# Layer 0's values loaded into block form, the order of loads, idle products in attention two, and a new order of the experts' tail

## The diff under test

- Layer 0's values are loaded head by head straight into their blocks (a third of the bytes), with the zeros written once at the start and the ones written by VectorE ahead of the scores; the mask is gone there. On SyncE this store and load come ahead of the loads of layer 1's weights and of everything else.
- Layer 0's first and second expert weights come next, then layer 1's weights. The zeros of the table of parts are written after the normed rows are stored.
- In layer 1, VectorE's half of the mask is done after the first unit's scores are shifted, not ahead of the scores.
- In attention of layer 1 each unit has two idle products ahead of the wait for its exponential and one ahead of the wait for its turned probabilities.
- In both tails the last second product comes ahead of both spreads of the last jobs; VectorE weights the second last job after it has made the places; the adds of the spread rows go bank by bank, and in layer 0 the statistics follow each.
- In layer 1 all four parts are read back by SyncE; before, ScalarE issued two of them.

```diff
--- before.py
+++ after.py
+BANKS_SPREAD = (SPREAD[0] + 2, SPREAD[0] + 2 + SPREAD[1] + 2)
...
+WARM_TURN, WARM_CONTEXT = 2, 1
...
-        def mask_values(eng, l, half, done):
-
-            eng.wait_ge(s_vld[l], 16 * 3)
+        def value_sums(eng, l, half):
+
             at, groups, n = value_block(l, half * NI // 2)
             wide = n + 3
-            into = [[groups * wide, NI // 2], [wide, groups]]
-            eng.tensor_tensor(view(vblk[:, 0:1], into + [[1, n]], at),
+            return eng.tensor_copy(view(vblk[:, 0:1], [[groups * wide, NI // 2], [wide, groups], [1, 3]], at + n),
+                                   view(cst("triple", TR), [[0, NI // 2], [0, groups], [1, 3]]))
+
+        def mask_values(eng, half, done):
+
+            value_sums(eng, 1, half)
+            eng.wait_ge(s_vld[1], 16 * 3)
+            at, groups, n = value_block(1, half * NI // 2)
+            wide = n + 3
+            eng.tensor_tensor(view(vblk[:, 0:1], [[groups * wide, NI // 2], [wide, groups], [1, n]], at),
                               view(vload[:], [[D, NI // 2], [n, groups], [1, n]], half * NI // 2 * D),
-                              view(cst(f"vhead{l}", TR), [[0, NI // 2], [n, groups], [1, n]]), ALU.mult)
-            eng.tensor_copy(view(vblk[:, 0:1], into + [[1, 3]], at + n),
-                            view(cst("triple", TR), [[0, NI // 2], [0, groups], [1, 3]])).then_inc(done[l], 1)
+                              view(cst("vhead1", TR), [[0, NI // 2], [n, groups], [1, n]]), ALU.mult).then_inc(done[1], 1)
 
...
-            for w, n in ((wq, "Wq"), (wk, "Wk"), (wv, "Wv"), (wo, "Wo")):
-                sp.dma_start(w[1][:], A["L1_attn_" + n].rearrange(chunked, p=CP)).then_inc(s_attw[1], 16)
...
                 sp.dma_start(value_dram[l].ap().rearrange("(t p) n -> p t n", p=128), vrow[:]).then_inc(s_vst[l], 16)
                 sp.wait_ge(s_vst[l], 16)
                 for r in range(3):
-                    by_image = bass.AP(value_dram[l], 0, [[D, L], [L * D, NI], [1, D]])
-                    sp.dma_start(vload[r * L:(r + 1) * L], by_image).then_inc(s_vld[l], 16)
+                    if l == 0:
+                        n = D // 3
+                        by_head = bass.AP(value_dram[0], n * r, [[D, L], [L * D, NI], [1, n]])
+                        sp.dma_start(view(vblk[r * L:(r + 1) * L, 0:1], [[D + 3, NI], [1, n]], n * r), by_head).then_inc(s_vld[0], 16)
+                    else:
+                        by_image = bass.AP(value_dram[1], 0, [[D, L], [L * D, NI], [1, D]])
+                        sp.dma_start(vload[r * L:(r + 1) * L], by_image).then_inc(s_vld[1], 16)
 
...
 
                 sp.wait_ge(s_xn, NT * (2 * l + 2))
                 sp.dma_start(rows_dram[l][1:, 0:D].rearrange("(t p) n -> p t n", p=128), xn[:]).then_inc(s_rows[l], 16)
+                if l == 0:
+                    blank_parts()
...
                 all_put(sp, l, more)
-                for k in range(0, CHOICES[l], 2):
+                for k in range(CHOICES[l]):
                     load_part(sp, l, k)
...
             values(0)
+            own_w1(0)
             own_w2(0)
-            blank_parts()
-            own_w1(0)
+            for w, n in ((wq, "Wq"), (wk, "Wk"), (wv, "Wv"), (wo, "Wo")):
+                sp.dma_start(w[1][:], A["L1_attn_" + n].rearrange(chunked, p=CP)).then_inc(s_attw[1], 16)
...
+            sp.dma_start(b2all[:], A["L1_ffn_b2"]).then_inc(s_rtw[1], 16)
+
             experts(0)
             values(1)
...
-            mask_values(pool, 0, 1, s_vp)
...
-            mask_values(pool, 1, 1, s_vp)
+            mask_values(pool, 1, s_vp)
...
-                if l:
-                    all_put(act, l, more)
-                    for k in range(1, CHOICES[l], 2):
-                        load_part(act, l, k)
                 act.wait_ge(s_tagged, l + 1)
                 act.wait_ge(s_yp[l], more * 2 + 4)
                 if SPREAD[l] == 2:
                     act.wait_ge(s_put[l][1], more * 16 + 16)
                 else:
-                    act.wait_ge(s_spread, SPREAD[0] + 1)
+                    act.wait_ge(s_spread, BANKS_SPREAD[0] + 1)
                 act.activation(yw[:, 1], ps[:, 4, D:2 * D], ACT.Identity, scale=hold[:, 1, 0:1], bias=zero_col[:]).then_inc(s_yw[l], 1)
...
-                ins = dve.memset(ps[:, bank, :], 0.0)
-            step(ins)
+                dve.memset(ps[:, bank, :], 0.0)
+            step(dve.memset(vblk[:, 0:NI * (D + 3)], 0.0))
...
-                if l:
-                    mask_values(dve, 1, 0, s_vv)
-                else:
+                if l == 0:
+                    value_sums(dve, 0, 0)
+                    value_sums(dve, 0, 1).then_inc(s_vv[0], 1)
...
-                    if u == 0 and l == 0:
-                        mask_values(dve, 0, 0, s_vv)
+                    if u == 0 and l:
+                        mask_values(dve, 0, s_vv)
...
-                weigh(more * 2 + 2, more + 1, 0, True)
                 place_slots(SPREAD[l] - 2, 0)
                 dve.wait_ge(s_tagged, l + 1)
                 place_slots(SPREAD[l] - 1, 1)
+                weigh(more * 2 + 2, more + 1, 0, True)
...
-                dve.wait_ge(s_spread, (SPREAD[0] if l else 0) + SPREAD[l])
-                for t in (0, 2):
-                    ins = dve.tensor_tensor(h[:, t:t + 2, :], spread_at(t, 2), h[:, t:t + 2, :], ALU.add)
+                for n, t in enumerate((0, 2, 4)):
+                    dve.wait_ge(s_spread, BANKS_SPREAD[l] - 2 + n)
+                    if t < 4:
+                        ins = dve.tensor_tensor(h[:, t:t + 2, :], spread_at(t, 2), h[:, t:t + 2, :], ALU.add)
+                    else:
+                        ins = dve.tensor_tensor(h[0:LAST, t, :], spread_at(t, 1, LAST)[:, 0], h[0:LAST, t, :], ALU.add)
                     if l:
                         ins.then_inc(s_hmoe, 1)
-                ins = dve.tensor_tensor(h[0:LAST, NT - 1, :], spread_at(NT - 1, 1, LAST)[:, 0], h[0:LAST, NT - 1, :], ALU.add)
-                if l:
-                    ins.then_inc(s_hmoe, 1)
-                else:
-                    step(ins)
-                    for t in range(NT):
-                        ins = dve.bn_stats(stats[:, t, :], h[:, t, :])
+                    else:
+                        step(ins)
+                        for r in range(t, min(t + 2, NT)):
+                            ins = dve.bn_stats(stats[:, r, :], h[:, r, :])
+                if l == 0:
                     step(ins)
...
                 def turn_probs(u):
-                    pe.wait_ge(s_ex[l], u + 1)
+                    if l == 0:
+                        pe.wait_ge(s_ex[l], u + 1)
                     if u >= 2:
                         pe.wait_ge(s_pt[l], u - 1)
+                    if l:
+                        keep_warm(2 + u % 2, WARM_TURN)
+                        pe.wait_ge(s_ex[l], u + 1)
                     for g in range(4):
                         ins = pe.transpose(ps[0:TR, 2 + u % 2, 128 * g:128 * g + 128], prob[:, u % 2, TR * g:TR * g + TR], ident)
                     ins.then_inc(s_ptp[l], 1)
 
                 def context(u):
-                    pe.wait_ge(s_pt[l], u + 1)
+                    if l == 0:
+                        pe.wait_ge(s_pt[l], u + 1)
                     if u == 0:
                         pe.wait_ge(s_vv[l], 1)
-                    if u == nu // 2:
-                        pe.wait_ge(s_vp[l], 1)
+                        if l == 0:
+                            pe.wait_ge(s_vld[0], 16 * 3)
+                    if u == nu // 2 and l:
+                        pe.wait_ge(s_vp[1], 1)
                     if l and u >= 2:
                         pe.wait_ge(s_cn[l], u - 1)
+                    if l:
+                        keep_warm(4 + u % 2, WARM_CONTEXT)
+                        pe.wait_ge(s_pt[l], u + 1)
...
                         ins = mm(spread_at(t, 1, rows)[:, 0], place[l][:, n, t, 0:rows], yw[:, s], n == 0 and t % 2 == 0, n == SPREAD[l] - 1)
-                    ins.then_inc(s_spread, 1)
+                        if t == NT - 1 or n == SPREAD[l] - 1 and t % 2:
+                            ins.then_inc(s_spread, 1)
...
                 turn_hidden(j + 1)
+                second(j + 1, more + 1, 1, True)
                 if SPREAD[l] == 2:
                     pe.wait_ge(s_idx[l], more * 2 + 5)
                 spread(SPREAD[l] - 2, j, 0)
-                second(j + 1, more + 1, 1, True)
                 spread(SPREAD[l] - 1, j + 1, 1)
 
```

More of the change, by code:

```diff
@@ L521, in experts @@
                 all_put(sp, l, more)
-                for k in range(0, CHOICES[l], 2):
+                for k in range(CHOICES[l]):
                     load_part(sp, l, k)
             values(0)
+            own_w1(0)
             own_w2(0)
-            blank_parts()
-            own_w1(0)
+            for w, n in ((wq, "Wq"), (wk, "Wk"), (wv, "Wv"), (wo, "Wo")):
+                sp.dma_start(w[1][:], A["L1_attn_" + n].rearrange(chunked, p=CP)).then_inc(s_attw[1], 16)
```

(16 more changed lines are left out.)

## The program it belongs to

```python
h = tok(x, tok_W, tok_b, pos_emb)                      # 576 x 192
h = h + attn0(layernorm(h), ...)                       # 3 heads, decay, group norm
h = h + ffn0(layernorm(h), router_w, wi, wo)           # top 1 of 8 experts, relu
h = h + attn1(layernorm(h), ..., rel_emb)              # 12 heads, relative positions
h = h + ffn1(layernorm(h), Wg, bg, Wge, bge, W1, b1, W2, b2)   # 2 of 4 groups, 2 of 8 experts each, gelu
```

```python
# attention of layer 0
scores = jnp.einsum('blhe,bmhe->bhlm', q, k) / jnp.sqrt(jnp.float32(hd))
weights = jax.nn.softmax(scores * decay[None], axis=-1)
o = jnp.einsum('bhlm,bmhe->blhe', weights, v)
# attention of layer 1
scores = (jnp.einsum('bhqd,bhkd->bhqk', Q, K) + jnp.einsum('bhqd,qkd->bhqk', Q, rel)) * scale
ctx = jnp.einsum('bhqk,bhkd->bhqd', jax.nn.softmax(scores, axis=-1), V)
```

## Where the time went without the edit

| what | value |
|---|---|
| time, median of 3 | 456.21 us (453.15 to 456.9) |
| profiled execution | 454.03 us, span 452.2 us |
| TensorE busy | 381.3 us, 84% of the span |
| VectorE, ScalarE, GpSimd busy | 197.2, 134.2, 101.2 us |
| attention of layer 0, 35 to 58 us | TensorE busy 6.38 us of 23.00, DMA share 0.95 |
| attention of layer 1, 196 to 236 us | TensorE busy 35.67 us of 40.00, granted clock 0.62 |
| experts of layer 1, 278 to 438 us | TensorE busy 158.52 us of 160.00, granted clock 1.00 |
| end, 438 to 452 us | TensorE busy 7.61 us of 14.00 |

### Its profile

How to read it: one execution, slowest core, us unless ns; L and a number is a source line. 1 busy time by engine, 2 the same in 40 slices (tenths; PEclk the granted TensorE clock), 3 DMA queues, 4 the chain that set the end, 5 groups by cost and what they waited for, 6 DMA issues and landing times.

```text
span 452.2 us, 8990 instructions
## 1 busy us (share of the span) xinstructions
PE 381.3 (84%) x2886; PEld 247.1 (55%) x2894; DVE 197.2 (44%) x662; ACT 134.2 (30%) x301; POOL 101.2 (22%) x117
## 2 busy tenths in 40 slices
PE   6996078815999999969997549999999999999985
PEld 6674044602666646535574234666666666666664
DVE  3412536573233351586556742433333433333336
ACT  1143014201333222533233013333333332333320
POOL 5300400002233010530000221333333333333300
PEclk9999559965999999985579656999999999999999
DMA  8537992101737611787081002578678697796894
GB/s 260 155 76 159 266 324 60 45 5 29 182 88 191 191 35 42 176 213 224 1 209 45 15 25 69 140 220 219 181 199 239 194 257 183 195 278 173 242 248 123
DMA packets 64803, 69.81 MB, mean 154 GB/s; under 512 B 14541, under 2 KB 53423, under 8 KB 64652
## 3 DMA queue, kind: packets, MB, share of 16 engines
q1 hardware_dynamic: 58732, 59.11, 49.8%
q0 software_dynamic: 3312, 6.68, 5.0%
q10 hardware_dynamic: 2736, 3.73, 2.8%
HBM read 110.63 MB, written 10.33 MB: 268 GB/s over the span
## 4 chain that ended last, share of the span: by engine, by line
PE 63%; DMA 14%; DVE 10%; SPq 6%; issue 3%; ACT 2%; DVEq 1%; ACTq 0%; POOLq 0%
PE ps L1263 51%; PE ps L1500 4%; DMA w<-in_L_ffn_W 4%; DMA vload<-values 3%; PE ps L1480 2%; PE ps L1369 2%; DMA decaytab<-powers 2%; DMA kblk<-in_L_ffn_W 1%; PE ps L1404 1%; DMA reltab<-early 1%; DMA rel<-reltab 1%; DMA early<-parts 1%; DVEq L364 1%; PE ps L1296 1%; SPq L414 1%
## 5 line engine op out<-in xcount | busy, mean ns | idle before, releaser
L1263 PE MATMUL ps<-kblk,xgT 96*64 96x384 f32 (+1 forms) x576 | 105.4, 509 | 1.1 <-ACT xgT L776 0.9
L1263 PE MATMUL ps<-w,hid 128*64 128x192 f32 x864 | 77.5, 326 | 1.3 <-DMA w<-in_L_ffn_W 1.3
L1263 PEld LDWEIGHTS ps<-w,hid 128*64 128x64 f32 x864 | 62.4, 136 | 20.7 <-issue 12.5
L1263 PEld LDWEIGHTS ps<-kblk,xgT 96*64 96x64 f32 (+1 forms) x576 | 39.3, 141 | 44.6 <-issue 41.5
L782 ACT ACTIVATE act_rows<-ps 128x384 f32<-128x384 f32 x72 | 35.3, 490 | 71.1 <-PE ps L1263 55.6
L621 POOL DMA_INDIRECT parts<-yw,into x31 | 31.6, 1019 | 110.8 <-DVE idx L1139 107.3
L1132 DVE TENSOR_TENSOR sel<-pos,table 128x320 bf16 x80 | 36.2, 493 | 38.8 <-issue 38.8
L614 POOL DMA_INDIRECT xg<-rows,idx x38 | 38.8, 1021 | 52.6 <-DVE idx L1139 43.5
L1263 PE MATMUL ps<-zero_bf 128*128 128x512 bf16 x159 | 38.6, 395 | 0.6 <-issue 0.3
L1180 DVE CAST into<-hold 128x1 uint32<-128x1 f32 x34 | 5.2, 154 | 75.1 <-PE ps L1263 75.1
L776 ACT ACTIVATE xgT<-ps 96x256 f32<-96x256 f32 x36 | 13.7, 381 | 78.2 <-PE ps L1480 78.1
(11 more groups left out here) (208 smaller groups left out, 452.1 us busy)
## 6 DMA issues: line engine op xcount, KB each, us to landing
w<-in_L_ffn_W SPq DMA_DIRECT2D x60, 576.0 KB
kblk<-in_L_ffn_W SPq DMA_DIRECT2D x60, 576.0 KB
w<-in_L_ffn_wo SPq DMA_DIRECT2D x20, 576.0 KB
kblk<-in_L_ffn_wi SPq DMA_DIRECT2D x20, 576.0 KB
vload<-values SPq DMA_DIRECT2D x6, 432.0 KB
reltab<-early ACTq DMA_DIRECT2D x5, 426.0 KB, 4.9
parts<-rel SPq DMA_DIRECT2D x2, 960.0 KB, 8.7
early<-in_patchesT SPq DMA_DIRECT2D x6, 288.0 KB, 3.7
```

The costliest lines, as they stand in the source:

```text
L1263: return pe.matmul(o, a, b, start=start, stop=stop, skip_group_check=True)
```

## A guess before measuring

With the wait for values gone, the scores were to set the pace in layer 0's attention; TensorE was taken as full at clock 0.50 in layer 1's. Sum: 456.2 - 16.7 - 2.5 - 2.5 + 1.5 = 436 us, range 428 to 446.

## On the chip

The edit saved 5.5% of the run time.

The changed kernel takes 425.0 us (median of 10 runs, 423.56 to 428.67), the kernel before in the same rounds 454.29 us. The ratio is 0.945, with an interval of 0.939 to 0.951. The kernel before spreads from 446.33 to 456.9 us, and the ratio compares the faster part of that spread alone, so it shows less than the difference of the medians, 29.3 us. The profiled execution of the changed kernel took 425.49 us, its span is 423.6 us; the span of the kernel before is 452.2 us, 28.6 us more.

A forecast was written before the change was run, and what follows sets the result against it.

The forecast's parts named there:

- The wait for the values: Attention of layer 0: values load early without mask, scores set the pace, probabilities turned at about 42.4 us; saves 16.7 us.
- The clock behind that wait: Attention of layer 0: the 16 context products, 2.87 us before, run at the upper clock; with other products saves about 2.5 us.
- Layer 0's tail: End of layer 0: ScalarE's weighting (about 1.3 us) and the adds by bank (about 1.2) together save 2.5 us.
- ScalarE's weighting of the last job: Layer 0's tail: this weighting, at 158.84 us before, no longer stands behind a spread; saves about 1.3 us.
- the adds by bank and the early statistics: Layer 0's tail: the forecast named the adds by bank, as a saving of about 1.2 us.
- Idle products in attention of layer 1: Three a unit on a full TensorE at clock 0.50: a rise part of the way through, no net effect.
- two outcomes: Idle products, attention of layer 1: about 9 us cost at the lower clock, or 4 us gained if the clock returns early.
- the price: Idle products, attention of layer 1: eleven took 2.54 us at the upper clock; three a unit at the lower cost about 9.
- Layer 1's mask between the first two units: Attention of layer 1: the mask behind the first unit's shift costs about 1.5 us of its 1.76.
- Layer 1's tail: End of layer 1: adds of the parts are on the chain and SyncE issues all eight reads in a row; no gain.

## Looking back

### Why the prediction was right, and which of its steps missed

The forecast was 436 us, 428 to 446, from 456.2, and the measured time is 425.0 us against 454.29. The way and most of the size came as forecast, but the time itself lies 3 us below the range; by the ratio, 0.945 of 456.2 us, it would be 431.1 us, inside it. The main part, the wait in attention of layer 0, was right in mechanism and size. Two steps that were forecast to give nothing gave time: the idle products in attention of layer 1, and the reads of the parts in the last tail. "Lead" below is how much earlier the changed kernel reaches the same point of the program than the kernel before.

**The wait for the values, forecast as 16.7 us: right, 16.5 us, and the main cause of the outcome.** The kernel before let TensorE stand from 41.7 to 58.1 us in attention of layer 0, because the values had to come back through DRAM and be masked, and VectorE's scores of the second unit stood behind that mask. With the values loaded straight into their blocks the first context product (probabilities times values) starts at 42.63 us instead of 59.14, and it waits only for the probabilities. The main share of it is the form and not the place among the loads. With layer 1's weights put back ahead of the values the kernel took 426.0 us, 1 us more than the changed one, and its first context product came at 42.46 us; the reload was then issued at 35.20 us and over by 39.05. With whole rows and the mask, at the early place, it took 437.1 us, and the product came at 50.92 us. So the form is enough for all of the 16.5 us as long as the reload is issued by 35.20 us (before, it was at 37.49 us, which was not run with the new form), and the early place with the ones written early gives about 8 of them. What the third of the bytes and the missing mask are worth each was not run.

**The clock behind that wait, forecast as 2.5 us: right, 3.0 us.** The forecast was that these products would run at the upper clock. The 16 context products take 1.54 us instead of 2.87; the granted clock is 1.00 from 42 us on, where before it was 0.50 until 67 us, and the lead grows from 16.5 to 19.5 us by the first selection of the experts. The Trainium skill says on its page "TensorE: Matmul & The Clock Gate", in Part 1, that "the default state is throttled, and activity releases the throttle"; the traces agree here, as the clock fell to 0.50 in the long wait before and stays at 1.00 in this stretch after.

**Layer 0's tail, forecast as 2.5 us: over-sized, 1.2 us.** From the last turning of hidden rows to the products behind the tail it takes 7.3 us (133.69 to 141.01 us) instead of 8.5 (152.98 to 161.50 us); with 0.2 us lost in the rounds ahead, the lead grows from 19.5 to 20.5 us. That is about the 1.3 us that ScalarE's weighting of the last job was to give, as it no longer stands behind a spread; the parts of this tail were not run one by one. The 1.2 us for the adds by bank and the early statistics did not come. VectorE was adding the part that was read back until 140.6 us, when the spreads were nearly done, and then ScalarE's square root stood behind four DMA issues of its own that took 2.53 us (2.55 before): it starts at 145.28 us, 20.5 us earlier than before's 165.78, no more.

**Idle products in attention of layer 1, forecast as no net effect with a rise part of the way through: this step missed.** The forecast saw two outcomes, 9 us lost if the clock stays low or 4 us gained if it comes back early, and took the middle. In fact the clock is back 8.6 us after the first scaling of scores, with three of eight units begun, and from there on a unit takes 3.01 us and not the 4.25 of the kernel before. These are scalings of two neighbouring units, first in the changed kernel, then in the kernel before:
```profile
191.94 0.61 DVE L933 TENSOR_TENSOR score<-ps,rel 128x432 f32<-128x432 f32 x1 [0.58 <-PE ps L1272]
...
194.95 0.61 DVE L933 TENSOR_TENSOR score<-ps,rel 128x432 f32<-128x432 f32 x1 [0.59 <-PE ps L1272]
```
```profile
212.50 0.61 DVE L925 TENSOR_TENSOR score<-ps,rel 128x432 f32<-128x432 f32 x1 [1.56 <-PE ps L1263]
...
216.75 0.61 DVE L925 TENSOR_TENSOR score<-ps,rel 128x432 f32<-128x432 f32 x1 [1.56 <-PE ps L1263]
```
Without the products the kernel took 436.2 us against 425.0, and from the first scaling to the jobs of the experts it took 63.4 us against 53.35: in the changed kernel they are worth 10 to 11 us. All six traced kernels that have the products got the clock back 5.9 to 9.9 us after the first scaling, the two that do not have them 31.5 us (the kernel before) and 42 us after it. Added alone to the kernel before, the products shorten the same stretch from 59.1 to 53.4 us; there the medians differ by 4 us, and the ratio, 1.003 (0.997 to 1.009), does not settle the time: the kernel before took as little as 441.5 us without them, in an execution with a mean granted clock of 0.924 where the profiled one had 0.898. What misled was the price. The forecast counted what the products cost at the lower clock, and too little of it: by its own row, 2.54 us for eleven at the upper clock, 24 of them at the lower cost 11.1 us and not 9. But that price holds only as long as the clock is low, and "TensorE is full" was read as "anything added is a loss", although it was full of work at half speed.

**Layer 1's mask between the first two units, forecast as a loss of 1.5 us: right in size.** With the mask ahead of the scores again the kernel took 423.7 us, 1.3 us less, and the stretch from the first scaling to the jobs 1.8 us less. But the clock was back 2.7 us sooner in that stretch as well, so how much of it is the mask's own length stays open. Mask and products together made the stretch 5.7 us shorter than in the profiled execution of the kernel before.

**Layer 1's tail, forecast as no gain: wrong, 2.0 us.** The forecast put nothing on giving all eight reads of the parts to SyncE. But ScalarE issued its reads at 439.79 us, behind its last activations, while SyncE had issued its own from 433.39 us. With ScalarE reading two of the four parts again, the tail took 13.4 us instead of 11.4, as the 13.5 us before, and the kernel 428.9 us. So the new order of the spreads gave nothing in this tail. The Trainium skill says on its page "DMA: Bandwidth & Descriptors", under "Issuing engines are not separate DMA queues", that several issuing engines save only the time of issuing; the traces agree, as here even that was lost to ScalarE's own work. These two rows of the kernel before, from its timeline, were there to be read:
```profile
433.39 0.47 SPq L381 DMA_DIRECT2D early<-parts  x1
...
439.79 0.52 ACTq L381 DMA_DIRECT2D early<-parts  x1
```

So of the 28.6 us between the two profiled executions 19.5 are layer 0's attention, 1.0 its experts and their tail, -0.5 the stretch up to layer 1's first scores, 5.7 layer 1's attention, 0.8 the rounds of its experts, and 2.0 the last tail. The forecast sum was 20.2 us; most of what it lacked is the clock in attention of layer 1 and the reads in the last tail. Why the rounds of layer 1's experts are 0.8 us shorter was not tried. The 5.7 us hold against the profiled execution of the kernel before; against those with a higher mean clock they may be less, and none of those was traced.

### What to carry to other kernels

Where an engine waits for data that is reshaped on its way, let the DMA write the final layout: the bytes fell to a third and the mask, with everything that queued behind it, went away, while a reload issued 4.2 us later made no difference. A stretch in which TensorE is full at the granted clock 0.50 is not at its limit; price idle products there at both clocks and run both, since the two outcomes lie on either side of zero. A DMA issue belongs on the engine that is free when its data is ready, and the rows of issue times in the tail tell which one that is.

### What the runs showed of the hardware

Without the idle products TensorE was busy 4.00 us of 4.00 in each stretch of 4 us from 188 to 216 us, and the granted clock stayed at 0.50 until 223 us; with three bf16 products of 128x512 in each unit it was back 8.6 us after the first scaling of scores. The Trainium skill ("TensorE: Matmul & The Clock Gate", Part 1) says that activity releases the throttle; the profile's busy time alone did not tell here when the clock would rise, as it rose 31.5 us after the first scaling in the kernel before and 42 us after it in the changed kernel without the products, both full of the same fp32 products. What makes these two differ was not found.

An operation on VectorE can be held for as long as one on GpSimd runs. In the kernel with whole rows and the mask at the early place, VectorE's shift of 128x432 scores took 2.55 us and ended at 49.24 us, 0.46 us after GpSimd's half of the mask had ended at 48.78; the same shift takes 0.61 us in the changed kernel, where GpSimd has no such work. In the kernel before, VectorE's copy of the ones (108x24) took 3.40 us and ended at 55.67 us, beside this row of GpSimd, which ended at 55.63; in the changed kernel two such copies take 0.25 us.
```profile
50.71 4.92 POOL L395 TENSOR_TENSOR vblk<-vload,table 108x1536 f32<-108x1536 f32 x1 [30.85 <-DMA vload<-values]
```
Not every operation was held: the scaling and the reduction of the scores between them took 0.60 us each at 45.42 and 46.05 us, while GpSimd's half was running. So a mask of 1.76 us on VectorE costs more than its length: from the landing of the values (43.74 us) to the first context product (50.92 us) it took 7.2 us.
